# Masking attention scores head by head, and feeding the value product head by head

**Profiler page.** The page is one execution under the profiler, slowest core; times in us unless marked ns, Lnnn a source line. Parts: engine busy times, 40 slices in busy tenths (PEclk is TensorE's granted clock), DMA queues, the critical chain, the costliest instruction groups (busy, mean ns, idle before and its releaser), DMA issues. The chain is left out here.

```text
span 945.1 us, 24800 instructions
## 1 busy us (share of the span) xinstructions
PE 848.1 (90%) x9254; PEld 717.9 (76%) x9254; DVE 526.1 (56%) x1504; ACT 462.2 (49%) x1030; POOL 455.5 (48%) x476
## 2 busy tenths in 40 slices
PE   4999999999999879879996799999958999999990
PEld 2777777777777769778783699998855789999990
DVE  5666676665666653336888674463867432222226
ACT  5545353543535325656886673433335444444443
POOL 3233343434345446477775101256040777677764
PEclk9999999999999999898998699999979999999995
DMA  7777800000000001344334000000050133222246
GB/s 250 269 275 284 357 13 12 17 6 23 8 15 16 14 26 43 94 121 126 103 95 70 1 1 3 5 2 1 1 226 1 54 85 87 76 89 89 84 112 178
DMA packets 72145, 78.75 MB, mean 83 GB/s; under 512 B 14285, under 2 KB 55892, under 8 KB 71536
## 3 DMA queue, kind: packets, MB, share of 16 engines
q1 hardware_dynamic: 61024, 59.02, 19.8%
q0 software_dynamic: 9152, 16.84, 5.3%
q10 hardware_dynamic: 1872, 1.58, 0.5%
HBM read 31.79 MB, written 47.64 MB: 84 GB/s over the span
## 5 line engine op out<-in xcount | busy, mean ns | idle before, releaser
L459 POOL TENSOR_TENSOR attn_qd<-attn_qT,attn_qpow 128x512 f32<-128x512 f32 x32 | 51.3, 1603 | 130.6 <-DVE attn_qT L793 130.6
L1353 ACT ACTIVATE routed_hT<-routed_hid,routed_B 128x256 f32<-128x256 f32 x160 | 65.8, 471 | 81.0 <-PE routed_hid L1276 81.0
L1798 POOL DMA_INDIRECT mixed<-ssm_H,ssm_target x78 | 82.4, 1056 | 36.6 <-issue 19.1
L1194 POOL DMA_INDIRECT results<-routed_outs,routed_target x80 | 78.6, 982 | 29.7 <-issue 16.9
L1179 POOL DMA_INDIRECT queue_in<-routed_XN,routed_slot x64 | 64.0, 1000 | 45.6 <-DVE routed_slot L1454 22.2
L1288 PE MATMUL routed_outp<-routed_W,routed_hT 128*128 128x128 f32 x640 | 77.8, 275 | 0.0
L1276 PE MATMUL routed_hid<-routed_cols,routed_W 128*128 128x256 f32 x320 | 75.8, 380 | 0.5 <-DVE routed_cols L1502 0.5
L1288 PEld LDWEIGHTS routed_outp<-routed_W,routed_hT 128*128 128x128 f32 x640 | 74.7, 192 | 0.1
L449 POOL DMA_INDIRECT sorted_rows<-attn_sent_rows,attn_slot x56 | 57.5, 1026 | 18.3 <-issue 14.2
L1276 PEld LDWEIGHTS routed_hid<-routed_cols,routed_W 128*128 128x128 f32 x320 | 57.7, 190 | 6.9 <-ACT routed_shared L1332 0.7
L323 ACT ACTIVATE attn_kd<-attn_turn,attn_kpow 128x256 f32<-128x256 f32 x56 | 23.5, 471 | 77.2 <-PE attn_turn L608 77.2
(11 more groups left out here) (348 smaller groups left out, 2222.4 us busy)
## 6 DMA issues: line engine op xcount, KB each, us to landing
sorted_rows<-attn_vacant SPq DMA_DIRECT2D x8, 2080.0 KB, 7.4
queue_in<-attn_empty SPq DMA_DIRECT2D x8, 645.0 KB, 7.6
routed_rows<-queue_in SPq DMA_DIRECT2D x40, 129.0 KB, 2.3
ssm_H<-sorted_rows SPq DMA_DIRECT2D x39, 130.0 KB, 2.1
results<-attn_zero SPq DMA_DIRECT2D x8, 512.0 KB, 7.9
ssm_turn_buf<-mixed SPq DMA_DIRECT2D x16, 256.0 KB, 3.3
routed_W<-m1w SPq DMA_DIRECT2D x2, 2048.0 KB, 10.2
xs<-x SPq DMA_DIRECT2D x8, 256.0 KB, 4.4
```

What stands on the lines that cost most here:

```text
L459: pool.tensor_tensor(wide(of_pair(qd, p)), wide(of_pair(qT, p)), qpow[:, p * P:(p + 1) * P].unsqueeze(1).to_broadcast([P, BATCH, P]), ALU. ...
L1194: pool.indirect_dma_start(results, bass.IndirectOffsetOnAxis(target[:, n:n + 1], 0), outs[t % KEPT_BACK][:, j * P:(j + 1) * P], None, boun ...
L1353: last = act.activation(hT[t % 2][:, m * GROUP:(m + 1) * GROUP], banks[q % 4][:, (m % 2) * GROUP:(m % 2 + 1) * GROUP], ACT.Silu, bias=B1[: ...
L1798: pool.indirect_dma_start(results, bass.IndirectOffsetOnAxis(target[:, 2 * q + j:2 * q + j + 1], 0), outs[q][:, j * P:(j + 1) * P], None, ...
```

**Timings so far.**

- time, median of 3 runs (lowest to highest): 946.42 us (945.23 to 951.18)
- span of the profiled execution: 945.1 us
- TensorE matmuls busy, of the span: 848.1 us (90%)
- VectorE busy, of the span: 526.1 us (56%)
- ScalarE busy, of the span: 462.2 us (49%)
- mask operations on VectorE: 32, from 29.6 to 332.4 us

**Computes.**

```python
q = _phi((x @ W_Q.T).reshape(b, t, H, DK))
k = _phi((x @ W_K.T).reshape(b, t, H, DK))
v = (x @ W_V.T).reshape(b, t, H, DK)
def step(carry, inp):
    S, z = carry
    qt, kt, vt = inp
    S = g4 * S + jnp.einsum('bhi,bhj->bhij', kt, vt)
    z = g3 * z + kt
    num = jnp.einsum('bhij,bhi->bhj', S, qt)
    den = jnp.sum(z * qt, axis=-1, keepdims=True) + EPS
    return ((S, z), num / den)
_, ys = jax.lax.scan(step, (S0, z0), (qT, kT, vT))
...
y = (outputs * gate).reshape(b, t, H * DK)
return y @ W_O.T
```

**Patch.** The mask is made by two VectorE operations, one for each head of the pair, and each raises the semaphore, which so counts 8 to a chunk where it counted 4. The value product takes all four sequences of the first head, after a wait for that head's mask, and then those of the second head, after a wait for the second. The scores of the next step wait for both masks, as they did for the one.

```diff
             def scores(i, p, first):
                 pe.wait_ge(s["phi"], at(i, 8, 2 * p + 2))
                 if not first:
-                    pe.wait_ge(s["a"], at(i, 4, p))
+                    pe.wait_ge(s["a"], at(i, 8, 2 * p))
...
             def values(i, p):
-                pe.wait_ge(s["a"], at(i, 4, p + 1))
                 pe.wait_ge(s["v"], at(i, 4, p + 1))
-                for b in range(BATCH):
-                    for h in range(2):
+                for h in range(2):
+                    pe.wait_ge(s["a"], at(i, 8, 2 * p + h + 1))
+                    for b in range(BATCH):
                         for rows in (slice(0, P // 2), slice(P // 2, P)):
...
             def masked(i, p):
                 dve.wait_ge(s["score"], at(i, 4, p + 1))
-                dve.tensor_tensor(a[:, :].rearrange("p (h b t) -> p h b t", h=2, b=BATCH),
-                                  score[:, :].rearrange("p (h b t) -> p h b t", h=2, b=BATCH),
-                                  mask[:, 2 * p * P:(2 * p + 2) * P].rearrange("p (h t) -> p h t", h=2).unsqueeze(2)
-                                  .to_broadcast([P, 2, BATCH, P]), ALU.mult).then_inc(s["a"], 1)
+                for h in range(2):
+                    dve.tensor_tensor(wide(a[:, h * WIDE:(h + 1) * WIDE]), wide(score[:, h * WIDE:(h + 1) * WIDE]),
+                                      mask[:, (2 * p + h) * P:(2 * p + h + 1) * P].unsqueeze(1).to_broadcast([P, BATCH, P]),
+                                      ALU.mult).then_inc(s["a"], 1)
```

**Outcome.** Change in run time: -0.27%.

| | before | after |
|---|---|---|
| time, median of 22 runs each (lowest to highest) | 945.70 us (941.76 to 952.83) | 943.57 us (939.54 to 953.97) |
| ratio after/before | | 0.9973, 95% interval 0.9961 to 0.9985 |
| span of the profiled execution | 945.1 us | 943.9 us |
| VectorE busy | 526.1 us | 528.7 us |

What follows compares the result with a forecast made beforehand. TensorE was taken to set the attention stage's pace, busy 95.01 of 100 us. Shorter waits for masks give 3 to 7 us, less 1 us charged for VectorE: net about 3 us, so 943.5 us, between 939.5 and 948.

Steps and rivals of the forecast that it cites:

- how much sooner a waiting product ends: Value product in the attention stage: where TensorE waits long for the mask, it ends 0.58 - 0.14 = 0.44 us sooner.
- every such wait pays: TensorE's waits for masked scores: eleven to nineteen, at 0.25 to 0.44 us each, give 3 to 7 us.
- what the second mask operation costs: VectorE in each of 32 steps: 0.14 us more, 4.5 us in all, of which 1 us is charged.
- The gain of 3 to 7 us: Sum over eleven to nineteen waits ahead of the value product, before the 1 us charged for VectorE's added work.
- The way to the slower side: VectorE's longer chain around the sorting delays later masks and the output; all 4.5 us reach the path, about 950 us.

**Why the prediction was right in the sum and wrong in two of its steps.**

Forecast were 943.5 us and a net gain of about 3 us; measured were 943.57 us and a ratio of 0.9973, about 2.5 us.

**The main cause.** In the first pair's step of each chunk the value product starts on the first head while the second is still being masked. It ends 0.36 us earlier, counted from the combined product (a chunk's output projection) that starts the turn of the loop; VectorE's division waits 0.19 instead of 0.67 us for it, and the state update and the combined product of the chunk before follow that much earlier. The loop's period, from one combined product to the next, falls from 41.09 to 40.74 us. With the change in that step alone the period is 40.74 us too (timed, that kernel took 945.12 us against 946.02, ratio 0.9994 with an interval of 0.9968 to 1.0020, too wide to tell). With the change everywhere but there the period is 41.21 us and the kernel is slower, 947.20 us against 945.61; of these 0.12 us a turn about 0.09 come from that kernel's form, in which the first pair's product starts 0.15 us behind its mask and not 0.06. With the change in that step and in the last chunk, the kernel is as fast as the whole change within the intervals when both are timed on one chip: 943.77 and 944.41 us, against 945.80.

These turns make up the gain. From the first chunk's combined product to the seventh's, six turns, the traces have 242.99 us before and 240.63 after, 2.36 us less, against about 2.5 us in the timed executions; a second trace of each kernel has 242.97 and 240.61, and the kernel with the first pair's part alone has 240.66. From the start of the last combined product on nothing is gained: 606.4 and 608.4 us to the end in the two traces before, 608.2 and 608.6 in the two after.

**Right: how much sooner a waiting product ends.** The forecast was 0.44 us where TensorE waits long. It was 0.40 us in the second pair's step, where TensorE had waited 1.00 us. In the first pair's, where it had waited 0.54 us, it was 0.36 us in the turn and 0.43 us from the mask's start.

**Wrong: that every such wait pays.** The forecast let eleven to nineteen waits pay 0.25 to 0.44 us each, since TensorE sets the pace of the stage. TensorE's idle time ahead of the product did fall, from 11.0 to 5.4 us, but in the second pair's step nothing came of it. There VectorE has normalizing and gating to do between the mask and the division, so it does not wait for the product; its state update comes at 13.01 us of the turn instead of 12.94, and the counting matmuls wait 0.49 us for it. With the state update moved ahead of the division's last product this wait was gone, the next scores started 0.60 us earlier, and the period was still 40.74 us: the third pair's mask stands behind VectorE's sorting work and started at 17.69 us of the turn either way. TensorE's 95 busy microseconds in 100 did not show that VectorE's chain of dependent operations sets the time of these steps.

**Wrong in size: what the second mask operation costs.** Forecast were 0.14 us a step, 2 x 0.68 - 1.22, and 4.5 us of VectorE time, of which 1 us was charged. One of the two takes 0.684 us, but both together 1.28 to 1.29 us: 0.06 to 0.07 us more than the one took, and 2.0 us in all (41.1 against 39.1). About 0.07 us a turn reaches the path, in the second pair's step: from its state update on, VectorE's operations stand that much later in the turn, up to the first pair's mask (36.19 us for 36.12).

**Luck in the sum.** The two errors act against each other: fewer waits paid than forecast, and the cost was smaller. The forecast's start, 946.42 us from three executions, also lay 0.7 us above the median of 22. That the forecast time is met to 0.1 us is luck in part. The gain of 3 to 7 us that it gave does not follow from its terms either, as eleven waits at 0.25 us give 2.8 and nineteen at 0.44 give 8.4 us, and less the 1 us charged a net of about 3 lies near the lower end. What paid was one step a chunk, by about 0.41 us, less 0.07.

The profiled executions of the two kernels differ by more than the turns of the loop. The combined products of the first chunk already lie 0.32 us apart (68.40 and 68.08 us), and two traces of one other kernel (the change in the first pair's step and the last chunk) have 67.99 and 68.93. From the seventh chunk's to the last the traces have 27.28 and 26.97 us; a second trace of the kernel before has 28.51, so that these 0.31 us cannot be put down to the change. By the last combined product the kernel is 3.0 us ahead. That product then ran for 5.44 instead of 3.81 us at a lower clock, and the profiled spans differ by 1.2 us.

**The way to the slower side**, VectorE's longer chain on the path, exists: with the two masks but the product as before the period is 41.29 us and the time 949.60 us, close to the 950 us named. That is luck: the 950 us put 4.5 us of VectorE time on the path, and the loop shows 0.20 us a turn, of which about 0.09 are the product's later start behind the masks in that kernel. In the whole change the earlier product outweighs the longer masks.

**Open.** The kernels without the first pair's part were slower than their periods explain: the two masks alone 0.43%, about 4 us, where 0.20 us a turn over seven turns gives 1.4 us, and the second pair's step alone 0.33%, where 0.13 us a turn gives 0.9 us. The traces narrow it without settling it. Over the six turns the two kernels lose 0.92 and 0.57 us against the kernel before (243.91 and 243.56 for 242.99). From the start of the last combined product on, where all the kernels run the same instructions, the two masks alone took 611.1 us, and the kernel before 606.4 and 608.4 in its two traces. The time of one kernel goes with the granted clock: of 28 executions of the kernel before, those at 0.963 took 942.8 to 943.3 us, and those at 0.951 and less 949.3 to 952.2. The median clock was 0.955 with the second pair's part alone and 0.9575 with the two masks alone, against 0.960 for the kernel before beside them. Why these two kernels lose more there was not isolated.

**What to carry to other kernels.**

When a wait is split so that a consumer can start on the first half, ask who waits for the consumer's end. Here the gain counted where the next engine in the chain stood idle for it (VectorE's 0.67 us ahead of the division); where that engine was still busy with other work in its own order, the time became a new wait a few operations later. TensorE's idle time ahead of an operation was no more than an upper bound (5.6 us less of it, 2.5 us gained), and the distance between two like events of successive turns is the measure of what is kept. A kernel that has only a part of a change should also be read for what its own form adds: here 0.09 of the 0.12 us that the kernel without the first pair's part lost in each turn.

**What the runs showed of the hardware.**

Two mask operations in a row take 1.28 to 1.29 us on VectorE, 0.08 us less than twice one (2 x 0.684), so their records overlap; one of double width takes 1.22 us. The Trainium skill, in "VectorE: DVE Perf Modes", section on the TRN2 errata, gives for a float32 tensor_tensor add of N elements (N + 151)/0.96 ns, 691 ns for 512; an estimate by it for 1,024 is 1,224 ns. The single records of these multiplies, 678 to 693 and 1,204 to 1,225 ns, agree; the estimate for two, 1.38 us, is more than the pair took.

TensorE's clock in the last chunk differs between executions of one kernel. The stretches around the last chunk's combined product in the two traces of the kernel before (busy times of PE, PEld, DVE, ACT and POOL, then the granted clock, the DMA share and GB/s):

```profile
338.00:344.00 6.00, 5.06 (x60) 4.89 (x62) 4.06 (x18) 0.20 (x1) 0.00 (x0) 1.00 0.05 15
```

```profile
339.00:345.00 6.00, 5.24 (x32) 5.27 (x33) 2.96 (x14) 0.21 (x1) 0.00 (x0) 0.72 0.02 4
```

In the first the clock is the full 2.4 GHz throughout; in the second, part of the stretch ran at 1.2 GHz (a mean of 0.72), and the same 32 matmuls took 5.44 instead of 3.81 us. TensorE's longest wait for a mask is in the last chunk, ahead of its third product, 2.73 us before the change and 2.28 after. Behind it the granted clock was 0.50 in both traces of the kernel before, and the product's 32 matmuls took 2.00 us there, 1.19 us in the trace after the change. The Trainium skill, in "TensorE: Matmul & The Clock Gate", Part 1, has these two levels in its table of states, and says of a kernel's start that the number of matmuls at the lower one varies from run to run; the two traces show such a difference late in the mixer. For a change worth 2 us this is as large as the effect: twelve timed executions of one kernel gave a ratio of 1.0000 on one chip, and twelve on another 0.9977.
